# DLRM tower: fifteen fields looked up by one-hot matmuls for two tiles, five for the next six, lane selection by predicated copies, per-tile layout points

### Which function is being tuned?

```python
# ids (2048, 39); 39 tables of 1000, 1250, 12500 or 125000 rows x 16, float32
e = jnp.stack([tbl_0[ids[:, 0]], ..., tbl_38[ids[:, 38]]], axis=1)   # (2048, 39, 16)
X0 = Xi = e
res = []
for W in (W0, W1):                       # (39*39, 128), (39*128, 128)
    z = jnp.einsum('bmd,bnd->bdmn', X0, Xi)
    z = z.reshape(z.shape[0], z.shape[1], 39 * Xi.shape[1])
    Xi = jnp.einsum('bdp,po->bod', z, W)
    res.append(Xi)
z = jnp.sum(jnp.concatenate(res, axis=1), axis=-1)                   # (2048, 256)
h = jnp.concatenate([z, dense_ctx], axis=1)                          # (2048, 272)
h = jnp.maximum(h @ W_top1 + b_top1, 0.0)
h = jnp.maximum(h @ W_top2 + b_top2, 0.0)
y = h @ W_top3                                                       # (2048, 1)
```

### What does the change do?

Fifteen fields (the five of 1000 rows and the ten of 1250, in rows of 8 and of 10 lanes, 125 partitions each) are looked up for tiles 0 and 1, and five for tiles 2 to 7; for tiles 8 to 15 all 39 are fetched. That makes 15 jobs: five of four tiles for the eights, five that each serve a pair of tens for two tiles in two rounds, and five of four tiles for the eights of tiles 4 to 7. Lanes are found by three or four predicated copies within the PSUM bank that halve the lanes left, and one copy out. The host hands over the tables with each partition's rows beside each other, the lane ids as an array of their own, and an identity in place of the spreading matrix. The load of the ids of tiles 1 to 15 comes later in the queue, the sums on W0 come between two jobs, part of the clearing of `xdiag` moves to VectorE and ahead of the jobs, the identity is made first on GpSimd, and TensorE's waits for W1 and the top network's weights move to their first use. The layout of a tile stands at fill 22, 20, 17 or 14 of the tile before, by the tile, with turns that follow it more closely. TensorE runs 14 matmuls whose output nobody reads after W0's high part is made, three behind each of tile 0's turns 1 to 3, and four before the first slot.

```diff
+BIG = [f for f in range(FIELDS) if f not in TENS + EIGHTS]
+ORDER = BIG + list(TENS) + list(EIGHTS)
+TEN_AT, EIGHT_AT = len(BIG), len(BIG) + len(TENS)
+LH, TEN, EIGHT = 125, 10, 8
...
+HEAD_JOBS = FIRST_JOBS + PAIR_JOBS
+JOBS = HEAD_JOBS + LAST_JOBS
+ROUNDS = FIRST_JOBS + 2 * PAIR_JOBS + LAST_JOBS
 OHS = 3
-SLOTS = ALL + Y_AT + 1
-def dlrm_tower(nc, ids, ids_looked, pick, lanes, dense_t, tables, select, select_t, w0_first, w0_second, w1, w_top1, b_top1, w_top2, b_top2, w_top3, y):
+W0_JOB = 10
+EIGHT_BITS, TEN_BITS = (4, 2, 1), (8, 4, 2, 1)
+CLEARED_ACT, CLEARED_DVE = 7, 4
...
+IDLE_FIRST, IDLE_TURN, IDLE_SUMS = 14, 3, 4
...
+        def lay_out_fill(t):
+            return 22 if t <= 2 else 20 if t == 3 else 17 if t <= 5 or t >= TILES - 4 else 14
+        def turn_fills(t):
+            return {14: (16, 18, 20, 22), 17: (19, 20, 22, 23), 20: (21, 22, 23, 24), 22: (23, 24, 24, 24)}[lay_out_fill(t)]
+        def turns_before(s):
             t, n = divmod(s, STEP)
-            k, odd = divmod(n - FIRST_TURN, 2)
-            return (t + 1, k) if k >= 0 and not odd and t + 1 < TILES else None
+            behind = [(t, k) for k in range(TX) if n == 0 and t > 0 and turn_fills(t)[k] == STEP]
+            return behind + [(t + 1, k) for k in range(TX) if t + 1 < TILES and turn_fills(t + 1)[k] == n]
+        order = [("turn", k) for k in range(TX)]
+        for fill in range(ALL):
+            order += [("turn", TX * t + k) for t, k in turns_before(fill)] + [("fill", fill)]
...
+        def fields_gathered(t):
+            return TEN_AT if t < TEN_TILES else EIGHT_AT if t < EIGHT_TILES else FIELDS
...
+        def job_rounds(n):
+            if n < FIRST_JOBS:
+                return n, n + 1
+            if n < HEAD_JOBS:
+                return 2 * n - FIRST_JOBS, 2 * n - FIRST_JOBS + 2
+            return n + PAIR_JOBS, n + PAIR_JOBS + 1
...
             for t in range(TILES):
                 u = t % 2
                 if t == 1:
                     pool.wait_ge(ids_in[1], 16)
                 wait(pool, xl_made, t - 1)
-                for f in range(GATHERED):
+                for f in range(fields_gathered(t)):
...
+            def spread_rows(n):
+                wait(pe, hot_made, n - 1)
+                pe.matmul(job_bank(n)[:], eye[:, n:n + 1].to_broadcast([JOBS, P]), high_rows, start=True, stop=True).then_inc(spread, 1)
+            def look_up(n):
+                pe.wait_ge(hot_made, n + 1)
+                for r in range(*job_rounds(n)):
+                    wait(pe, looked_made, r - 1)
+                    out = gps[r % 2]
+                    if FIRST_JOBS <= n < HEAD_JOBS:
+                        pair, u = n - FIRST_JOBS, r - job_rounds(n)[0]
+                        for a in range(2):
+                            last = pe.matmul(out[:, a * TEN * D:(a + 1) * TEN * D],
+                                             hot[0:LH, n % OHS, (2 * a + u) * P:(2 * a + u + 1) * P],
+                                             tens_sb[:, 2 * pair + a, :], start=True, stop=True)
+                    else:
+                        f = n if n < FIRST_JOBS else n - HEAD_JOBS
+                        for a in range(LT):
+                            last = pe.matmul(out[:, a * P:(a + 1) * P], hot[0:LH, n % OHS, a * P:(a + 1) * P],
+                                             eights_sb[:, f, :], start=True, stop=True)
+                    last.then_inc(found, 1)
             pe.wait_ge(high_made, 1)
-            pe.wait_ge(small_in, 16 * (2 + len(LOOKED)))
-            for k in range(LOOKS + 1):
-                if k < LOOKS:
-                    spread_rows(k)
-                if k >= 1:
-                    look_up(k - 1)
-            pe.wait_ge(w0_halved, 1)
-            pe.wait_ge(selt_in, 16)
-            for c in range(FILLS):
-                last = pe.matmul(mps[0:FIELDS, 0:CH], selt[:, c, :], w0[:, c, :], start=(c == 0), stop=(c == FILLS - 1))
-            last.then_inc(diag_summed, 1)
+            pe.wait_ge(eye_in, 16)
+            spread_rows(0)
+            spread_rows(1)
+            pe.wait_ge(eights_in, 16)
+            for n in range(JOBS):
+                if n == FIRST_JOBS:
+                    pe.wait_ge(tens_in, 16)
+                look_up(n)
+                if n + 2 < JOBS:
+                    spread_rows(n + 2)
+                if n == W0_JOB:
+                    pe.wait_ge(w0_halved, 1)
+                    pe.wait_ge(selt_in, 16)
+                    for c in range(FILLS):
+                        last = pe.matmul(mps[0:FIELDS, 0:CH], selt[:, c, :], w0[:, c, :], start=(c == 0), stop=(c == FILLS - 1))
+                    last.then_inc(diag_summed, 1)
...
@@ -391,6 +453,7 @@
             def layer2(t, n):
                 if n == 0:
+                    pe.wait_ge(w1_in, 16)
                     pe.wait_ge(g_copied, GROUPS * (t + 1))
...
@@ -403,6 +466,9 @@
             def top1(t, n):
                 if n == 0:
+                    pe.wait_ge(terms_in, 16 * 2 * len(TERMS))
+                    pe.wait_ge(biases_in, 16 * PARTS)
+                    pe.wait_ge(top_in, 16 * 4)
...
+            def keep_busy(n):
+                for _ in range(n):
+                    pe.matmul(mps[:], w0h[:, 0, :], w0h[:, 0:4, :].rearrange("k c n -> k (c n)"), start=True, stop=True)
+            pe.wait_ge(w0_made, 4)
+            keep_busy(IDLE_FIRST)
             pe.wait_ge(ident_made, 2)
             pe.wait_ge(sel_made, 1)
             for k in range(TX):
                 turn_x(0, k)
+                if k > 0:
+                    keep_busy(IDLE_TURN)
             for s in range(AHEAD):
                 sum_pairs(s)
             pe.wait_ge(w0_made, 5)
-            pe.wait_ge(terms_in, 16 * 2 * len(TERMS))
-            pe.wait_ge(biases_in, 16 * PARTS)
-            pe.wait_ge(w1_in, 16)
-            pe.wait_ge(top_in, 16 * 4)
+            keep_busy(IDLE_SUMS)
             for s in range(SLOTS):
                 if s + AHEAD < ALL:
-                    if turn_before(s + AHEAD):
-                        turn_x(*turn_before(s + AHEAD))
...
+                act.activation(hot[0:LH, n % OHS, :], bank, ACT.Relu, bias=1.0, scale=-1.0).then_inc(hot_made, 1)
             act.wait_ge(zeros_made, 1)
-            for g in range(GROUPS):
+            def clear(g):
                 act.copy(xdiag[:, g, :, :, :].rearrange("p e k m -> p e (k m)"),
                          zeros.unsqueeze(1).to_broadcast([P, GB, XK])).then_inc(diag_cleared, 1)
+            for g in range(CLEARED_ACT):
+                clear(g)
+            act.wait_ge(lanes_in, 16)
+            for n in range(JOBS):
+                one_hot(n)
+            for g in range(CLEARED_ACT + CLEARED_DVE, GROUPS):
+                clear(g)
             act.wait_ge(ones_made, 3)
             lay_out(0)
...
+            for g in range(CLEARED_ACT, CLEARED_ACT + CLEARED_DVE):
+                dve.memset(xdiag[:, g, :, :, :].rearrange("p e k m -> p (e k m)").bitcast(F32), 0.0).then_inc(diag_cleared, 1)
+            dve.wait_ge(lanes_raised, 3)
+            for k, bit in enumerate(TEN_BITS):
+                dve.tensor_scalar(ten_bits[:, k, :, :], ten_lanes, bit, None, ALU.bitwise_and).then_inc(lanes_made, 1)
+            dve.wait_ge(lanes_made, len(EIGHT_BITS) + len(TEN_BITS))
+            def pick_lane(n):
+                for r in range(*job_rounds(n)):
+                    done = halvings(r)
+                    dve.wait_ge(found, r + 1)
+                    if FIRST_JOBS <= n < HEAD_JOBS:
+                        pair, u = n - FIRST_JOBS, r - job_rounds(n)[0]
+                        rows = gps[r % 2][:, 0:2 * TEN * D].rearrange("b (a l d) -> b a l d", a=2, l=TEN)
+                        for k, bit in enumerate(TEN_BITS):
+                            wait(dve, halved, done)
+                            left = min(bit, TEN - bit)
+                            dve.copy_predicated(rows[:, :, 0:left, :],
+                                                ten_bits[:, k, u, 2 * pair:2 * pair + 2].unsqueeze(2).unsqueeze(3).to_broadcast([P, 2, left, D]),
+                                                rows[:, :, bit:bit + left, :]).then_inc(halved, 1)
+                            done += 1
+                        out = emb[u][:, TEN_AT + 2 * pair:TEN_AT + 2 * pair + 2, :]
+                    else:
+                        f, first = (n, 0) if n < FIRST_JOBS else (n - HEAD_JOBS, LT)
+                        rows = gps[r % 2][:].rearrange("b (a l d) -> b a l d", a=LT, l=EIGHT)
+                        for k, bit in enumerate(EIGHT_BITS):
+                            wait(dve, halved, done)
+                            dve.copy_predicated(rows[:, :, 0:bit, :],
+                                                eight_bits[:, k, first:first + LT, f].unsqueeze(2).unsqueeze(3).to_broadcast([P, LT, bit, D]),
+                                                rows[:, :, bit:2 * bit, :]).then_inc(halved, 1)
+                            done += 1
```

(142 more changed lines are left out.)

68 lines of the change are left out of this document (28 added, 40 removed).

### Where does the old version spend its time?

The page is one execution under the profiler, slowest core; times in us unless marked ns, Lnnn a source line. Parts: engine busy times, 40 slices in busy tenths (PEclk is TensorE's granted clock), DMA queues, the critical chain, the costliest instruction groups (busy, mean ns, idle before and its releaser), DMA issues.

```text
span 846.3 us, 13655 instructions
## 1 busy us (share of the span) xinstructions
PE 803.7 (95%) x4960; PEld 707.7 (84%) x4960; DVE 557.3 (66%) x946; ACT 533.6 (63%) x1033; POOL 522.8 (62%) x550
## 2 busy tenths in 40 slices
PE   4847799999999999999999999999999999999998
PEld 2636688889898989889898989899898989899897
DVE  3895685676766666676767666675757666675850
ACT  3775675575757576675757576665757576665821
POOL 6777777777777777777777777777577671000000
PEclk9977999999999999999999999999999999999999
DMA  6314212121122212121121212121121212010000
GB/s 177 106 22 99 60 24 68 23 69 24 23 58 27 62 23 70 23 70 23 23 63 25 60 23 70 23 69 23 39 49 25 55 23 65 16 63 17 17 1 1
DMA packets 66611, 38.07 MB, mean 45 GB/s; under 512 B 50294, under 2 KB 62872, under 8 KB 66544
## 3 DMA queue, kind: packets, MB, share of 16 engines
q1 hardware_dynamic: 49136, 32.71, 13.9%
q0 software_dynamic: 17408, 4.49, 6.8%
HBM read 21.17 MB, written 15.99 MB: 44 GB/s over the span
## 4 chain that ended last, share of the span: by engine, by line
PE 83%; POOL 11%; issue 4%; ACT 0%; DMA 0%; DVE 0%; POOLq 0%
PE mps L400 16%; POOL emb L302 11%; PE zps L356 10%; PE x1ps L368 10%; PE x1ps L369 10%; PE x1ps L370 9%; PE gps L390 4%; PE gps L388 4%; PE gps L389 4%; PE mps L420 3%; PE x1ps L375 3%; PE zps L347 3%; PE mps L409 2%; PE mps L410 2%; PE x1ps L365 2%
## 5 line engine op out<-in xcount | busy, mean ns | idle before, releaser
L302 POOL DMA_INDIRECT emb<-tbl_dram,ids_all x544 | 522.1, 960 | 178.4 <-issue 164.7
L491 ACT ACTIVATE zh<-zps 128x512 fp32r<-128x512 f32 x384 | 228.7, 596 | 140.8 <-PE zps L356 140.2
L636 DVE TENSOR_TENSOR zl<-zps,zh 128x512 fp32r<-128x512 f32 x384 | 263.2, 686 | 59.6 <-ACT zps L492 58.9
L492 ACT ACTIVATE zps<-zps 128x512 f32<-128x512 f32 x384 | 228.3, 595 | 0.0
L655 DVE COPY gt<-gps 128x320 f32<-128x320 f32 x256 | 125.0, 488 | 136.2 <-PE gps L390 135.1
L356 PE MATMUL zps<-x2t,sel 80*128 80x512 f32 x384 | 171.4, 447 | 5.5 <-issue 4.4
L400 PE MATMUL mps<-gt,w_sb 128*128 128x128 f32 x1248 | 162.0, 275 | 0.0
L400 PEld LDWEIGHTS mps<-gt,w_sb 128*128 128x128 f32 x1248 | 157.3, 192 | 4.0 <-issue 0.2
L368 PE MATMUL x1ps<-zh,w0h 128*128 128x512 f32 x384 | 153.4, 400 | 0.0
L369 PE MATMUL x1ps<-zh,w0l 128*128 128x512 f32 x384 | 152.7, 398 | 0.0
L370 PE MATMUL x1ps<-zl,w0h 128*128 128x512 f32 x384 | 151.5, 395 | 0.0
(11 more groups left out here) (84 smaller groups left out, 752.8 us busy)
## 6 DMA issues: line engine op xcount, KB each, us to landing
xrows<-x SPq DMA_DIRECT2D x16, 960.0 KB, 3.8
xdiag<-xrows SPq DMA_DIRECT2D x256, 40.0 KB
emb<-tbl_dram,ids_all POOLq DMA_INDIRECT x544
wt<-w_top_dram SPq DMA_DIRECT2D x2, 512.0 KB
gt<-w_first_dram SPq DMA_DIRECT2D x1, 384.0 KB, 5.2
dense<-part_rows SPq DMA_DIRECT2D x6, 64.0 KB
gt<-w_second_dram SPq DMA_DIRECT2D x1, 320.0 KB
gt<-tbl_dram SPq DMA_DIRECT2D x5, 62.5 KB
```

The source lines that it names most:

```text
L302: pool.indirect_dma_start(emb[u][:, f, :], None, tables[f], bass.IndirectOffsetOnAxis(ap=ids_all[:, t, f:f + 1], axis=0)).then_inc(emb_in[ ...
L491: act.activation(zh[:, s % ZRING, :], src, ACT.Square).then_inc(zh_made, 1)
L492: act.activation(src, src, ACT.Square).then_inc(zf_made, 1)
L636: dve.tensor_tensor(zl[:, s % ZRING, :], src, zh[:, s % ZRING, :], ALU.subtract).then_inc(zl_made, 1)
```

### How long did it take before?

| what | value |
|---|---|
| time, median of 3 | 848.68 us |
| the profiled execution: time, span | 848.11 us, 846.3 us |
| PE busy | 803.7 us (95%) |
| DVE, ACT busy | 557.3 us (66%), 533.6 us (63%) |
| POOL busy | 522.8 us (62%), 544 indirect DMAs |
| stretch 70 to 120 us: PE busy, mean granted clock | 42.53 us, 0.90 |
| stretch 120 to 400 us: PE busy, mean granted clock | 277.92 us, 0.99 |
| stretch 400 to 800 us: PE busy, mean granted clock | 400.00 us, 1.00 |

### Did it help?

The kernel now needs 1.8% less time.

The changed kernel took 832.18 us (median of four runs, 831.61 to 832.68) against 847.94 us of the kernel before (median of four, 846.93 to 849.1): a ratio of 0.9818, 95% interval 0.9807 to 0.983. The profiled execution has a span of 829.4 us against 846.3.

The account below looks back on a forecast made before the run. TensorE was taken as always busy from about 120 us, so only the start, early tile borders and GpSimd's fetching could matter: 848.7 - 17.7 - 1.5 - 9 + 5 = 825.5 us, range 817 to 834.

Parts of the forecast that it names:

- The start: Ahead of tile 0's first fill: shorter picks and no late-weights wait move that fill from 73.7 to 56 us, 17.7 us.
- the end of the picks: VectorE before tile 0's layout: from 12.5 us, 13 us of eights, 1.5 for W0, 12 of tens, ending near 39.
- The half clock at the first fills: TensorE after the first fill: half-clock matmuls (0.63 against 0.40 us) go, a gain of 1.5 us.
- The tile borders: TensorE at tiles 1 to 3: about 9 us gained from vanished waits for rows, 5 us lost to new waits.
- the waits for rows: Tiles 1 and 2: the 4.15 us stall, a smaller one and the slow matmuls after each vanish, about 9 us.
- the cost of the late layouts: Tiles 1, 2 and 3: turns close behind layouts and three in a row leave TensorE waiting 1 to 3 us each, 5 us.
- GpSimd keeps ahead: GpSimd's fetching: 564 fetches at 1.265 us end near 718 us, before tile 15's layout is due near 736.
- The slower side of the forecast: GpSimd's fetching: at 1.36 us spacing tile 15's rows come 34 us late, end near 858 us; chance of slower 0.03.

### Why the forecast held, and which of its terms did not

**The main cause.** The kernel is 1.8% faster (832.18 against 847.94 us) because ten fields more are looked up for tiles 0 and 1, so that GpSimd has fewer rows to fetch for them and the rows of tile 1 are complete about 25 us sooner. The last fetch of tile 1 before and in the changed kernel, in GpSimd's timelines:

```profile
88.82 0.95 POOL L302 DMA_INDIRECT emb<-tbl_dram,ids_all  x1 [0.30 <-issue]
...
63.62 0.94 POOL L355 DMA_INDIRECT emb<-tbl_dram,ids_all  x1 [0.30 <-issue]
```

In the kernel before its issue ends at 89.8 us, and tile 1's first turn came at 94.1 us; now it ends at 64.6 us. With layouts and look-ups varied alone, the four times are:

| | layouts at 14 | late layouts |
|---|---|---|
| ten fields fetched for tiles 0 and 1 | 847.13 us | 840.5 us |
| ten fields looked up | 824.02 us | 832.18 us |

With the layouts at fill 14, everything else in the change is worth nothing that can be told from noise (847.13 us, ratio 0.9992, 0.9982 to 1.0002), though the first fill came 13.3 us earlier; the ten look-ups then bring 23.1 us, and moving the layouts late takes 8.2 us back. In the traces the look-ups' gain is 1.7 us at the first fill, 21.3 at tile 1 and 24.1 from tile 2 on. The kernel before with only the faster picks says the same of the start: it began 6.7 us earlier and took 847.86 us, the ratio 0.9999. So with the layout at fill 14 an earlier start is worth nothing until the rows of the next tile are there. With the late layouts it is worth something even so: with the ten fields fetched and the layouts late the kernel took 840.5 us (ratio 0.9915), and TensorE waited 8.82 us for tile 1 where it waited 19.44 with the layouts at fill 14. No run moves the layouts of the kernel before alone.

**The start: forecast 17.7 us, measured 14.6.** The first matmul of the first layer moved from 73.72 to 59.11 us. The start of the first pick (12.09 us, forecast 12.5), the pick of eights (1.24 us, forecast 1.3) and the round of tens (1.18 us, forecast 1.2) were sized well; the term that failed is the end of the picks, 43.4 us instead of 39. VectorE waited 5.2 us in five places for TensorE's look-up matmuls, which the sum had put at nothing. Three of the waits (1.04, 1.26 and 1.22 us) stand before 20.5 us, where a look-up took TensorE 2.03 to 2.08 us against 1.16 later; the kernel before shows the same, with picks 2.5 us apart up to 22.9 us and 1.86 behind it. The longest (1.50 us) stands behind the sums on W0, which the change puts between two jobs. Of these 4.4 us the rest of VectorE's chain gave 1.6 back: from the picks' end to the layout's end it took 6.9 us, where the forecast had 8.5, so the layout ended at 50.3 us against 47.5. From there to the first matmul 8.8 us were measured, 8.5 forecast. In the kernel before it was 10.7 us, with a wait of 4.39 us that ends at this matmul:

```profile
72.73 1.19 PE L356 MATMUL zps<-x2t,sel 80*128 80x512 f32 x2 [4.39 <-issue]
```

The profile names nothing that ended it; the program has the waits for the weights of the second layer and the top network there, and with them moved it is gone.

The Trainium skill ("VectorE: DVE Perf Modes", section on the TRN2 errata) gives a fp32 `tensor_tensor` add of N elements as N + 151 cycles at 0.96 GHz; that is 0.69 us for 512 elements, and the masked product of the kernel before took 0.69 us. Put to a predicated copy of 256 elements, which the page does not treat, the same formula gives an estimate of 0.42 us; the trace has 0.43. For the round of tens, five operations of 320 elements in all, the estimate is 1.12 us, against 1.18 measured; most of it is the fixed part.

**The half clock at the first fills: forecast 1.5 us, measured 1.5, but not a gain.** In the kernel before the granted clock is 0.50 (1.2 GHz) from 70.6 to 77.3 us, where TensorE waited until 72.7 us, and 1.00 (2.4 GHz) after it. The 27 idle matmuls took away the slow ones (0.63 against 0.40 us each), yet without them the first fill came 1.45 us earlier and the next tile at the same time: 830.79 us without, 832.18 with, and 0.1 us between the two traces from tile 1 on. The layout had ended at 50.3 us, and the first turn had to stand until 52.3 us behind 14 idle matmuls.

**The tile borders: forecast +9 and -5 us, measured +8.2 and -7.2.** From tile 0's second quarter to tile 3 the changed kernel wins only another 1.0 us net (its lead goes from 16.1 to 17.1 us), where 4 were forecast. The run with every layout at fill 14 parts the two terms: there the same stretch wins 8.2 us, so the waits for rows and the slow matmuls behind them were sized well. The failed term is the cost of the late layouts, 5 us forecast and 7.2 us measured; with the 0.5 us by which that run also started earlier it is the 7.7 us between the traces, and the run took 824.02 us (ratio to before 0.9723, 0.97 to 0.9747). A turn one fill behind its layout waits for it (5.1 us at three borders), and three turns in a row make the next pair sum wait for VectorE's copies (3.8 us).

**The structure of the sum.** The sum came out 6.7 us under the measured 832.18 us, with the measured time inside the range: the gain was put at 23.2 us and was 15.8. The start (3.1 us), the late layouts (2.2) and the waits for rows (0.8) account for 6.1 of the 7.4 us missing; the rest is the difference between the traces (17.0 us at tile 15) and the medians. The sum also added the start's gain and the border's gain as if they were independent. They are not: the runs without the look-ups show that the wait at tile 1 is the difference between two events, the arrival of the rows and TensorE's progress. The forecast never set the two beside each other. That adding them did no harm here is partly luck: the rows came forward by 25 us, more than the 14.6 us by which TensorE did.

**GpSimd keeps ahead: right, by less than the average told.** It issued 564 fetches without a break and ended at 716.9 us (718 was forecast). But the due times are earlier than I had put them, since fill 14 comes 16 us into a tile, not 28. Fetching five fields more for tiles 4 to 7 as well used the slack up: the rows came late at tiles 7 to 11, by 4.55 us at tile 9 and 6.29 us at tile 11, and the kernel took 836.52 us. In the changed kernel no wait for rows shows behind the start. The slower side of the forecast asked for 1.36 us between fetches; from 51 us on they stood 1.26 us apart in the mean.

### What carries over to other kernels?

When a prologue feeds a pipeline that also waits for a slow stream of fetches, note for each of the first tiles when its data arrive and when its turn would come; shortening the prologue is worth only what the next tile's data allow, here nothing at all without the look-ups as long as the layout stood at its old place. A later layout point is right while the data are late (it was worth 6.6 us) and wrong once they are in time (it cost about 8 us), so a schedule tuned for one state of the data must be tried again after the other part has changed. Before idle work is put in to keep TensorE's clock up, compare what it delays with the slow matmuls that it saves: here both were about 1.5 us.

### What did the runs show of the hardware that was not expected?

In the stretch from 10 to 20 us of the changed kernel the profile gives a granted clock of 1.00, yet TensorE's matmuls there are slow. Timeline of TensorE in the changed kernel, a spreading matmul before and behind 20.5 us, and a look-up early and later:

```profile
18.03 0.60 PE L364 MATMUL zps<-h,gt 15*128 15x512 bf16 x1
18.57 2.03 PE L381 MATMUL gps<-gt 125*128 125x128 f32 x8
20.53 0.39 PE L364 MATMUL zps<-h,gt 15*128 15x512 bf16 x1
...
36.71 1.16 PE L381 MATMUL gps<-gt 125*128 125x128 f32 x8
```

The spreading matmul takes 0.60 us until 20 us and 0.39 behind it, as 0.63 and 0.40 us stand beside each other at the first fills of the kernel before, where the granted clock is 0.50 (70.6 to 77.3 us) and then 1.00. The trace explains the 1.00: its first clock record stands at 20.4 us, and the profile counts time without a record as full clock. In the kernel before the first record stands at 22.8 us, and there too the first 0.39 us matmul follows at once (22.84 us). So ahead of the first record the durations tell the clock and the share of 1.00 does not. Traffic of the DMA engines is no likely cause of the slowness, for they move more from 30 to 35 us (279 GB/s against 167 from 10 to 20 us), where the same matmul takes 0.39 us. The Trainium skill ("TensorE: Matmul & The Clock Gate", section "What's actually happening") says that the throttled state is the default and that activity releases it; the durations of the first jobs agree with a start at the lower of the two levels, 1.2 GHz. How long the slow stretch lasts differs between kernels: with five look-up jobs fewer the first record came only at 36.3 us, and the look-up matmuls ran slowly to the last of them.
